# Two token tiles at a time in routing, three bits at a time in the threshold search, and edge flags inside the attention pass

### Which function is being tuned?

```python
x = x + L0_gnn(layernorm(x), ...)      # relational sums over edges
# L0_ffn: the 6249 nodes with the highest router logit go through a gelu network
weights = einsum('bsd,do->bso', x, wr) + br
_, idx = top_k(weights, k); sel_idx = idx[:, :k - 1]          # k = 6250
x = x + scatter(gelu(sel @ w1 + b1) @ w2 + b2) * w_sel + layernorm(x)
# L1_gnn: attention over the edges of a node, 4 heads of 64
alpha = leaky_relu(a_src[src] + a_dst[dst], 0.2)
w = exp(alpha - max_per_dst); w = w / sum_per_dst
x = x + elu(segment_sum(xp[src] * w, dst) + bias)
# L1_ffn: 8 experts of 256 -> 512 -> 256, the best two of every node
gate_scores = layernorm(x) @ Wg + bg
_, idx = top_k(gate_scores, 2)
x = x + sum of the two experts' outputs
```

### What was edited?

It has three parts. In the threshold search each pass tries seven candidates (three in the first) side by side and so fixes three bits; eleven passes stand unrolled. The block of the edge flags is dropped; its loads, its VectorE chain and its store stand at the head of the attention pass's block, in buffers that the pass doesn't need yet, and half of the sums is cleared after the flags are stored. The routing pass works on pairs of tiles and stands unrolled, 49 times: most operations are twice as wide, the normalised rows are written straight into the buffer that is scattered (a ring of five) instead of by way of `sums`, the bias is added by ScalarE before the transpose, the ranking's two GpSimd operations are gone and VectorE ranks by one comparison against its own transpose, and the counts of a pair are applied two pairs later.

```diff
# the search of the threshold, VectorE
-                    with v.Fori(0, 32) as i:
-                        k = i * (OPS - 1) + 2
+                    k = 2
+                    for i, shift in enumerate(SHIFTS):
+                        n = 3 if i == 0 else DIGITS
                         v.wait_ge(done, k)
-                        v.tensor_tensor(cand[:, :], prefix[:, :], bit[:, :], ALU.bitwise_or).then_inc(done, 1)
-                        as_value(k + 1)
+                        v.scalar_tensor_tensor(out=cand[:, 0:n], in0=digits_i[:, 0:n], scalar=shift, in1=prefix[:, 0:1].broadcast_to([P, n]),
+                                               op0=ALU.logical_shift_left, op1=ALU.bitwise_or).then_inc(done, 1)
+                        as_value(k + 1, n)
                         v.wait_ge(done, k + 3)
-                        v.tensor_scalar(over[:, :], logits[:, :], value[:, :].bitcast(F32), None, ALU.is_ge).then_inc(done, 1)
+                        v.tensor_tensor(enough[:, 0:n, :], logits[:, :].unsqueeze(1).broadcast_to([P, n, NT]),
+                                        value[:, 0:n].bitcast(F32).unsqueeze(2).broadcast_to([P, n, NT]), ALU.is_ge).then_inc(done, 1)
                         v.wait_ge(done, k + 4)
-                        v.tensor_reduce(count[:, :], over[:, :], AX.X, ALU.add).then_inc(counted, 1)
+                        v.tensor_reduce(count[:, 0:n], enough[:, 0:n, :], AX.X, ALU.add).then_inc(counted, 1)
                         v.wait_ge(total, i + 1)
-                        v.tensor_scalar(taken[:, :], psC, float(KEEP), -1.0, ALU.is_ge, ALU.mult).then_inc(done, 1)
+                        v.scalar_tensor_tensor(out=reached[:, 0:n], in0=psC[:, 0:n], scalar=float(KEEP), in1=digits[:, 0:n],
+                                               op0=ALU.is_ge, op1=ALU.mult).then_inc(done, 1)
                         v.wait_ge(done, k + 5)
-                        v.tensor_tensor(taken[:, :], taken[:, :], bit[:, :], ALU.bitwise_and).then_inc(done, 1)
+                        v.tensor_reduce(digit[:, :], reached[:, 0:n], AX.X, ALU.max).then_inc(done, 1)
                         v.wait_ge(done, k + 6)
-                        v.tensor_tensor(prefix[:, :], prefix[:, :], taken[:, :], ALU.bitwise_or).then_inc(done, 1)
-                        v.tensor_scalar(bit[:, :], bit[:, :], 1, None, ALU.logical_shift_right).then_inc(done, 1)
-                    k = 32 * (OPS - 1) + 2
+                        v.scalar_tensor_tensor(out=prefix[:, :], in0=digit[:, :], scalar=shift, in1=prefix[:, :],
+                                               op0=ALU.logical_shift_left, op1=ALU.bitwise_or).then_inc(done, 1)
+                        k += 7
...
-                    with pe.Fori(0, 33) as i:
+                    for i in range(PASSES + 1):
+                        n = 1 if i == PASSES else 3 if i == 0 else DIGITS
                         pe.wait_ge(counted, i + 1)
-                        pe.matmul(psC, ones[:, :], count[:, :], start=True, stop=True).then_inc(total, 1)
-                    pe.wait_ge(counted, 34)
+                        pe.matmul(psC[:, 0:n], ones[:, :], count[:, 0:n], start=True, stop=True).then_inc(total, 1)
+                    pe.wait_ge(counted, PASSES + 2)
                     pe.wait_ge(tri, 1)
...
+            spare_halves = [sums[:, 0, 5 * ROW:7 * ROW], sums[:, 1, 0:7 * ROW]]
+            source, ends = (spare_halves[0][:, k * ROW:(k + 1) * ROW].bitcast(I32) for k in range(2))
+            before, after, chunk_ends, chunk_first = (spare_halves[1][:, k * ROW:(k + 1) * ROW].bitcast(I32) for k in range(4))
+            goes_on, loop, loops = (spare_halves[1][:, k * ROW:(k + 1) * ROW] for k in range(4, 7))
+            alone = chunk_first[0:1, :]
+            edge_flags = sums[:, 0, 0:5 * ROW].rearrange("p (k c e) -> p k c e", k=KR, c=5)
+            whole = at(st, "s7_whole", [P, 1])
...
# SyncE of the pass block
-                    load_edges(0, 0)
-                    load_edges(1, 1)
+                    sp.dma_start(source[:, :], a["src_row"]).then_inc(rows_in, 16)
+                    sp.dma_start(ends[:, :], a["dst_row"]).then_inc(rows_in, 16)
+                    sp.dma_start(before[:, :], a["dst_before"]).then_inc(rows_in, 16)
+                    sp.dma_start(after[:, :], a["dst_after"]).then_inc(rows_in, 16)
...
+                    sp.wait_ge(edges_made, 1)
+                    sp.dma_start(edge_rows.rearrange("(q k) c e -> q k c e", k=KR), edge_flags[:, :, :, :]).then_inc(edges_out, 16)
+                    sp.wait_ge(joins_ready, 1)
+                    sp.dma_start(whole_rows, by_head[:, 3, :, :].rearrange("b h s -> b (h s)")).then_inc(edges_out, 16)
+                    sp.wait_ge(edges_out, 32)
+                    load_edges(0, 0)
+                    load_edges(1, 1)
...
# ScalarE
+                    act.wait_ge(info_made, 1)
...
# VectorE: the flags chain, unchanged but for its buffers, now stands here
+                    then(v.tensor_copy(joins[:, :, :], psJ))
+                    v.sem_inc(info_made, 1)
-                    v.memset(sums[:, :, :], 0.0).then_inc(cleared, 1)
+                    v.memset(sums[:, 1, :], 0.0).then_inc(cleared, 1)
...
-                    v.wait_ge(cleared, 8)
+                    v.wait_ge(edges_out, 32)
+                    v.sem_inc(begun, 1)
+                    v.memset(sums[:, 0, :], 0.0).then_inc(cleared, 1)
+                    v.wait_ge(cleared, 9)
...
# GpSimd
...
-                    def order(t, b):
-                        pool.wait_ge(compared, 2 * t + 2)
-                        pool.sem_inc(order_go, 1)
-                        pool.tensor_tensor(ties[:, b, :, :], ties[:, b, :, :], lower[:, :, :], ALU.mult).then_inc(ordered, 1)
-                        pool.wait_ge(ordered, 2 * t + 1)
-                        pool.tensor_tensor(wins[:, b, :, :], wins[:, b, :, :], ties[:, b, :, :], ALU.add).then_inc(ordered, 1)
+                    def root(q):
+                        pool.wait_ge(guarded, q + 1)
+                        if q > 1:
+                            pool.wait_ge(normed, 2 * q - 2)
+                        pool.tensor_tensor(rstd[:, q % 2, :], ve[:, q % 2, :], neg_half[:, 0:1].broadcast_to([P, 2]), ALU.pow).then_inc(rooted, 1)
+                    def scatter(q):
+                        pool.wait_ge(tokens_in, q + 1)
+                        pool.wait_ge(placed, 2 * q + 2)
+                        for j in range(2):
+                            for k in range(2):
+                                pool.indirect_dma_start(out=exp_rows[:, :], in_=moved[:, q % MOVED, j, :], in_offset=None,
+                                                        out_offset=bass.IndirectOffsetOnAxis(ap=slots[:, 2 * q + j, k:k + 1], axis=0)).then_inc(scattered[q % MOVED], 16)
+                    for q in range(PAIRS):
+                        root(q)
+                        if q > 2:
+                            scatter(q - 3)
+                    for q in range(PAIRS - 3, PAIRS):
+                        scatter(q)
+                    for b in range(MOVED):
...
# ScalarE
+                    def hold(q):
+                        for k in range(HALVES):
+                            act.activation(sums[:, k, 2 * q * P:2 * (q + 1) * P], sums[:, k, 2 * q * P:2 * (q + 1) * P], ACT.Identity,
+                                           bias=bias[:, k:k + 1]).then_inc(held, 1)
+                    def exp_below(q):
+                        act.wait_ge(unturned, q + 1)
+                        if q > 1:
+                            act.wait_ge(x3_done, q - 1)
+                        act.activation(below[:, q % 2, :, :], psX[q % 2], ACT.Relu, scale=-1.0).then_inc(least_done, 1)
+                        act.wait_ge(least_done, q + 1)
+                        act.activation(below[:, q % 2, :, :], below[:, q % 2, :, :], ACT.Exp, scale=-1.0).then_inc(below_done, 1)
+                    def tokens(q):
+                        if q >= MOVED:
+                            act.wait_ge(scattered[q % MOVED], 64 * (q // MOVED))
+                        act.activation(moved[:, q % MOVED, :, D].bitcast(I32), token_i[:, 2 * q:2 * q + 2], ACT.Copy).then_inc(tokens_in, 1)
...
# TensorE
+                    def number(q):
+                        pe.wait_ge(masked, q + 1)
+                        if q > 1:
+                            pe.wait_ge(counted, 2 * q - 2)
+                        two = mask[:, q % 2, :, :].rearrange("p j x -> p (j x)")
+                        pe.matmul(psC[q % 2][:, 0:2, :].rearrange("p j x -> p (j x)"), upto[:, :], two, start=True, stop=True)
+                        pe.matmul(psC[q % 2][:, 2:4, :].rearrange("p j x -> p (j x)"), ones[:, :], two, start=True, stop=True).then_inc(numbered, 1)
...
# VectorE
+                    def positive(q):
+                        v.wait_ge(least_done, q + 1)
+                        v.wait_ge(x_in[q % 2], 16 * (q // 2) + 16)
+                        if q > 2:
```

(204 more changed lines are left out.)

569 lines of the change are left out of this document (182 added, 387 removed).

### Where does the old version spend its time?

How to read it: one execution, slowest core, us unless ns; L and a number is a source line. 1 busy time by engine, 2 the same in 40 slices (tenths; PEclk the granted TensorE clock), 3 DMA queues, 4 the chain that set the end, 5 groups by cost and what they waited for, 6 DMA issues and landing times. The chain is left out here.

```text
span 6898.8 us, 121204 instructions
## 1 busy us (share of the span) xinstructions
PE 4788.1 (69%) x25311; PEld 4056.1 (59%) x25311; DVE 4095.3 (59%) x12690; ACT 2084.0 (30%) x5432; POOL 4394.9 (64%) x5013
## 2 busy tenths in 40 slices
PE   9955555555555565897376777777767756589997
PEld 4435555555555554796265556565555644389996
DVE  5565555555555577433577777777777767634442
ACT  3300000000000033232144444444444445456664
POOL 1257777777777764354677777777777567744443
PEclk9987777777777787898577777767777755599998
DMA  7843333333333365112444444444444243344445
GB/s 294 320 160 105 104 105 104 104 105 104 104 105 104 104 193 171 41 63 76 129 113 114 114 113 113 114 113 115 114 113 114 75 151 114 103 71 72 71 71 127
DMA packets 376252, 810.39 MB, mean 117 GB/s; under 512 B 90131, under 2 KB 234211, under 8 KB 362374
## 3 DMA queue, kind: packets, MB, share of 16 engines
q0 software_dynamic: 210480, 527.37, 29.2%
q1 hardware_dynamic: 137990, 158.65, 7.4%
q10 hardware_dynamic: 27568, 122.44, 4.8%
HBM read 578.71 MB, written 242.27 MB: 119 GB/s over the span
## 5 line engine op out<-in xcount | busy, mean ns | idle before, releaser
L1337 POOL DMA_INDIRECT s_rows<-xp_table,s_index x1664 | 1644.1, 988 | 506.9 <-issue 466.7
L325 POOL DMA_INDIRECT s_rows<-rel_table,s_staged x1664 | 1582.7, 951 | 535.2 <-issue 496.7
L354 PE MATMUL s_part<-s_pick,s_rows 128*128 128x128 f32 x6656 | 1192.8, 352 | 926.8 <-DMA s_rows<-rel_table,s_staged 730.3
L354 PEld LDWEIGHTS s_part<-s_pick,s_rows 128*128 128x128 f32 x6656 | 1104.4, 259 | 1015.7 <-DVE s_pick L362 923.7
L1458 PE MATMUL s_part<-s_pick,s_scaled 128*128 128x128 f32 x6656 | 1421.4, 371 | 378.2 <-DVE s_scaled L1614 358.9
L1458 PEld LDWEIGHTS s_part<-s_pick,s_scaled 128*128 128x128 f32 x6656 | 1192.5, 262 | 574.0 <-issue 287.6
L375 DVE TENSOR_TENSOR sums<-sums,s_part 128x256 f32 x1666 | 703.0, 422 | 932.4 <-PE s_part L354 751.6
L1629 DVE SCALAR_TENSOR_TENSOR sums<-sums,s_old_share,s_part 128x256 f32 x1666 | 793.7, 476 | 427.1 <-PE s_part L1458 293.0
L1371 ACT ACTIVATE s_apart<-window,s_local 128x128 f32<-128x128 f32 x1664 | 531.7, 390 | 1143.4 <-PE s_part L1458 1083.2
L1614 DVE TENSOR_TENSOR s_scaled<-s_rows,s_share 128x256 f32<-128x256 f32 x1664 | 688.4, 414 | 83.9 <-issue 82.0
L362 DVE TENSOR_SCALAR s_pick<-window,s_local,s_weight 128x128 f32<-128x128 f32 x1669 | 640.2, 384 | 14.0 <-issue 0.2
(11 more groups left out here) (358 smaller groups left out, 6010.3 us busy)
## 6 DMA issues: line engine op xcount, KB each, us to landing
rel_table<-s_rows ACTq DMA_DIRECT2D x98, 1024.0 KB
s_rows<-exp_rows SPq DMA_DIRECT2D x212, 132.0 KB, 2.1
s_rows<-rel_table,s_staged POOLq DMA_INDIRECT x1664
s_rows<-xp_table,s_index POOLq DMA_INDIRECT x1664
s_edges<-edge_rows SPq DMA_DIRECT2D x208, 80.0 KB
xp_table<-s_xp ACTq DMA_DIRECT2D x49, 264.0 KB, 3.9
s_x<-in_x SPq DMA_DIRECT2D x98, 128.0 KB, 4.1
s_x<-in_x SPq DMA_DIRECT2D x49, 256.0 KB, 3.9
```

Of the source, the lines that this page charges most:

```text
L325: pool.indirect_dma_start(out=rows[:, s, :], out_offset=None, in_=rel_table[:, :], in_offset=bass.IndirectOffsetOnAxis(ap=staged[:, 2 * s ...
L354: mm = pe.matmul(part[s % PARTS][:, k, :], rows[:, s, k * P:(k + 1) * P], pick[:, s % PICKS, :], start=True, stop=True)
L1337: pool.indirect_dma_start(out=rows[:, b * BATCH + s, :], out_offset=None, in_=xp_table[0:NP, :], in_offset=bass.IndirectOffsetOnAxis(ap=in ...
```

### What were the times without the change?

| what | value |
|---|---|
| time, median of 3 | 6895.01 us |
| the profiled execution | 6900.57 us, span 6898.8 us |
| TensorE matmul busy | 4788.1 us (69%) |
| VectorE busy | 4095.3 us (59%) |
| ScalarE busy | 2084.0 us (30%) |
| GpSimd busy | 4394.9 us (64%) |
| gathers of the attention pass, L1337 | 1664, 1644.1 us busy, 506.9 us idle before them, 466.7 of it "issue" |
| last clearing in front of the pass, L1689 | 21.18 us, 128x25344 |
| a VectorE operation on 128x256, L1967 / on 128x512, L587 | 0.42 us / 0.69 us |
| a VectorE operation on 128x1664, L1191 | 1.89 us |

### What happened to the run time?

Change in run time: -3.4%.

The changed kernel takes 6660.45 us (median of 8 runs, 6653.83 to 6664.45) against 6896.19 us for the kernel before beside it (8 runs, 6889.89 to 6901.43): a ratio of 0.9657, 95% interval 0.9647 to 0.9668, or 236 us less. The profiled execution has a span of 6657.6 us, 241.2 less than the one before.

A forecast was written before the change was run, and what follows sets the result against it. The prediction took routing as paced by GpSimd, with VectorE nearly as busy, and added the gains of three successive stretches: 113 + 44 + 52 = 209 us saved, so 6686 us, range 6645 to 6735.

The forecast's parts named there:

- The routing term: Routing pass in pairs: 49 x 6.6 = 323 us against 98 x 4.5 = 441, 118 saved, less some 5.
- the allowance for coupling: Routing pass: with GpSimd at 6.2 us, VectorE near 6.3 and TensorE near 5.9 coupled, a pair was taken as 6.6.
- 5 had been added: Routing pass: some 5 us taken off the saving for the scattered bias loads at the start.
- The search term: Threshold search: 32 bits at 2.59 us, 83 us, become eleven passes of about 3.6 us, 39; 44 us saved.
- The flags term: Edge flags ahead of attention: gathers start about 60 us earlier, buffers and VectorE's work nearly fill that; about 52 us saved.
- The way to slower: Unrolled search passes and routing pairs: 4.5 us stalls, once per search pass, twice per pair, giving about 7160 us; slower 0.03.

### Why was the forecast right, and where its terms were off?

**What happened.** The routing pass gave 162 of the 236 us: with it alone in the kernel before, the time fell from 6898.2 to 6736.0 us. The pass is paced by GpSimd in both kernels. GpSimd's work for two tiles fell from 9.3 to 5.8 us: the two ranking operations took 1.5 of it and the addition of eps 0.6, one power for two tiles instead of two saves 0.4, and four scatters in a row cost 1.28 us each with their gap, where two between small operations cost 1.50, which saves 0.9. For the changed kernel this was tested: two 128x128 operations of 0.44 us added to GpSimd made it 61 us slower; the power taken off, with VectorE's work unchanged, made it 32 us faster. For the kernel before it is read from the trace, where GpSimd waits clearly for another engine only 4.0 us in 420. The threshold search gave 43 us in the traces, and the flags inside the attention block 33 there. With the flags alone in the kernel before, 41 us were measured; routing and flags alone together leave 33 us of the 236 for the search, 10 less than the traces give it, about as much as the unchanged part of the attention pass differs from kernel to kernel (below).

**The routing term: right mechanism, size 50 us short.** The forecast was 113 us. It took 6.6 us a pair: 6.2 for GpSimd, 6.3 for VectorE and 0.3 for the coupling between them. Measured are 5.82 for GpSimd and the pair, and at most 5.13 for VectorE. GpSimd's four scatters of 1.29 us had their gaps in them already, and 0.4 us before the first came on top; scatters and gaps take 5.1 us, not 5.6, while the power takes 0.72, not 0.6. VectorE's 6.3 is near the plain sum of its operations' durations, 6.4 a pair in the changed kernel, but these overlap: its small operations of 0.15 to 0.17 us start as close as 0.07 us apart, and it is busy 4.7 us a pair. And the allowance for coupling was not needed: the scatters run three pairs behind, so GpSimd always has work. That is 49 x 0.78 = 38 us. Another 14 lie in the old step, taken as 4.5 us a tile where it is 4.64. The start and end of the pass give 2 us back: beyond its steps the pass holds 51 us after and 44 before, 7 more, and 5 had been added. In both kernels 18 to 19 us of that are one wait of VectorE for a load of rows, issued just behind the loads of the expert weights; that is the next thing to look at in this pass.

**The search term: right.** 44 us forecast, 42.9 measured. A pass of seven candidates takes 3.66 us where 3.6 was forecast; its two operations over 686 elements are 0.87 us each, where 0.8 was. No kernel has the search alone, so this rests on the two traces.

**The flags term: 52 us forecast, 33 in the traces.** The step that failed is that the gathers start earlier by the whole stage with its barriers, about 60 us. The stage ahead ended 60.8 us before the first gather, as read, but not all of that could go: 12.8 us remain there (3188.9 to 3201.7), and the start moved 47.9 us. For 10.1 of the 12.8 no engine runs, in both kernels; the border behind the flags, which did go, held only 3.5 such us. The forecast had then taken off 8 us, as it had the buffers nearly full; no gather of the changed kernel waited for one. Instead 15.0 were given back. 10.8 of them are gathers issued during the flags chain, 2.9 are slow gathers later in the pass, where kernels with the same code differ by up to 9, and 1.5 lie behind the last gather. A gather that is issued while VectorE runs a scan over 1664 elements takes 3.83 us instead of 0.95. Four more such scans raised the loss beside the chain to 20.1 us, and eight reductions of the same total length, with one input each, to only 11.9. So it is not the load on VectorE that slows a gather, but above all its operations with two inputs in SBUF. The Trainium skill says so in "GPSIMD Engine Reference", section "Key points": GpSimd shares its SBUF interfaces with VectorE, with contention from VectorE instructions in a 2-port mode or with two SBUF inputs. The trace agrees, with 2.9 us for one scan. The kernels' times don't show it as cleanly: the scans cost 2 us and the reductions took 7 off, and that level stays unexplained.

**The way to slower** that was named, stalls of 4.5 us in unrolled code, did not come. The search has one such operation of 5.32 us, in its first pass, and none behind it; the unrolled pairs step at 5.82 us without any, once all engines run.

The routing pass gave 49 us more than forecast and the flags 19 less. That the sum, 6686 against 6660, is closer than its largest part is luck.

### What carries over to other kernels?

Read for each stage which engine has no gap of its own, count all that it does in one step, and price a change by what leaves that engine. In the routing pass that was enough: VectorE got the ranking operations on top and still waited. When a block is folded into the next one, keep the border that remains in the sum, at its own size (10.1 us with every engine idle at one border here, 3.5 and 1.1 at two others), and look at which operations of one engine now run beside an engine that used to be alone.

### What did the runs show of the hardware?

- A gather on GpSimd (0.95 us) that starts while VectorE runs an operation with two inputs in SBUF ended about 0.8 us after that operation (0.74 to 0.82, in one place 1.12): it took 3.83 us beside a scan of 3.62 us, and 1.6 to 2.6 beside a two-input operation of 1.89 us. Beside the reduction and the copy of 1.89 us, one input each, it stayed at 0.95. Beside a one-input operation that did its 1664 elements in only 1.09 us, it took 1.40.
- A scatter on GpSimd costs more behind arithmetic: 0.97 us behind another scatter, 1.07 on average and up to 1.17 behind a power of 128x2, 1.48 behind two operations of 128x128.
- With one way of ending a block in the code (clear the semaphores, then a barrier of all engines), the stretch with every engine idle is 10.1 us behind the stage that ends ahead of the flags, in both kernels, and in the kernel before 3.5 us between flags and attention and 1.1 ahead of routing. What makes the difference was not tested.
- Identical code of the 2170 us attention pass loses 61.3 to 70.6 us to slow gathers behind its first 60 us, from kernel to kernel, which blurs any effect below some 9 us there.
